# A fused graph and state-space stage on one core: another order of its units, remainders by TensorE, small operations off VectorE, no pair sums on GpSimd

## The chip, the cores and the metric

One core of a Trainium2 chip runs the whole program in one launch. The metric is the device time in microseconds (us). In what follows PE is TensorE (PEld its weight loads), DVE is VectorE, ACT is ScalarE, POOL is GpSimd and SP is the queue that issues most DMAs.

## The reference

Four graph layers run over 4096 nodes with 128 features, each as `x = layernorm(x + layer(x))`: a graph attention (GAT), a GCN followed by a Mamba scan, a normalised GCN, and an attention that propagates twice. The change touches only the second layer:

```python
h = relu(adj @ x @ gcn_w + gcn_b)
h = (h - mu) * rsqrt(var + EPS) * ln_g + ln_b
xz = h @ w_in                                   # 128 -> 2 * 256
xc, z = xz[:, :256], xz[:, 256:]
u = silu(sum(xpad[k:k+L] * conv_w[:, k] for k in range(4)) + conv_b)
dbc = u @ w_xp                                  # 8 + 16 + 16 columns
dt = softplus(dbc[:, :8] @ w_dt + b_dt)
B, C = dbc[:, 8:24], dbc[:, 24:]
dA = exp(dt[:, :, None] * A); dBu = dt[:, :, None] * B[:, None, :] * u[:, :, None]
hst = dA_t * hst + dBu_t;  y_t = hst @ C_t      # scan over the 4096 nodes, 256 x 16 states
y = (y + u * D_skip) * silu(z)
out = y @ w_out
```

## The kernel before, in words

`build_program` runs five stages one after the other: the attention pass `gat`, `mamba_stage`, `gcn_stage`, and the attention passes `spread` and `mix`. Only `mamba_stage` is changed. It lies between about 312 and 1052 us of the span.

The nodes are cut into 8 chunks of 512. The 256 inner channels are D = 2 tiles of 128 partitions. A chunk has 16 units, one for each state n, so there are 128 units m. For each unit:

- PE `spread(m)` (L1205) brings row n of B to all partitions in PSUM, as a sum of three bfloat16 parts (`bc`).
- DVE `drive(m)` (L1507) multiplies du by it into X[m % 4], and signals `B_used`; then two scans (L1546) run over the 512 nodes, one for each tile.
- ACT `decay(m, d)` (L1397) computes the dA of a scan; a ring of three holds them. After the scans ACT copies the last column to `state` (L1426).
- POOL multiplies the scanned X by C (L1099), which SP loads from memory (L1024) two units ahead.
- PE `add(m - 2)` (L1219) sums X into `ps_y` by a float32 matmul with the identity. In four of the sixteen units (`PAIRED`) POOL first adds two X tiles (L1102), and PE adds only their sum.

Between these units the same engines prepare chunk k = c + 1 and finish chunk c - 1, at fixed unit numbers n written out by hand in each engine's loop. Every engine runs its own queue in order. In the order of the dependencies: PE gathers adj @ x for chunk c + 2 (L1125), ACT `keep_ax` (L1295), PE `hidden` (L1135, L1137, the bias by a one-row matmul), ACT `relu` (L1302), DVE `moments_h` (L101 to L106), POOL `h_power` (L1072), DVE `offset_h` (L1481), ACT `normalize_h` (L1308), PE `turn`, ACT `keep_hT`, PE `project_x`, ACT `keep_x` (L1332), `first_tap` (L1340) and `next_tap` (L1347) with POOL `add_tap` (L1080), ACT `keep_u` (L1360, Silu), PE `low_rank` (L1186), ACT `keep_rows` (L1365, L1368), PE `times` (L1196), ACT `keep_dt` (L1380, L1381) and `logs` (Exp L1386, Ln L1388), POOL `inputs` (L1085, L1088), which gives dt and du of the next chunk. The three parts of B and C are made by DVE `rest` (L1487), ACT `mid_part` (L1375) and DVE `low_part` (L1493). For the chunk before: DVE `readout` (L1513) of ps_y with silu(z), PE `output` (L1149), DVE `residual` (L1518), `moments_x`, POOL `x_power` (L1076), DVE `offset_x` (L1527), ACT `normalize_x` (L1315). PE `project_z` (L1178) and ACT `keep_z` (L1355, Silu) give silu(z). All the small matmuls share one PSUM bank, `work`.

The core of PE's loop, in which the add stands ahead of the spread:

```python
                if m >= LAG:
                    add(m - LAG)
                if m + 1 < UNITS:
                    spread(m + 1)
                if c + 2 < STEPS:
                    gather(c + 2, n, False)
```

Of the kernel before, what the change touches and what calls it, by code (L numbers as in the profile page):

```python
# [26 lines left out]
P = 128  # L27
# [821 lines left out]
def mamba_stage(nc, kept, dram):  # L849
# [11 lines left out]
    PAIRED = (1, 3, 5, 11)  # L861
    DT0 = PARTS * ROWS

# [4 lines left out]
    with Arena(nc, "mamba") as a:  # L868
# [9 lines left out]
        w_dt, gcn_b, ones = w_rows[DT0:DT0 + RANK, :], w_rows[0:1, 0:P], w_rows[0:1, P:2 * P]  # L878
# [14 lines left out]
        bc_rest = ax  # L893
        h = a.sb("h", [P, BLOCKS, FEAT], F32)
        dbc = h[:, :, :].rearrange("p b f -> p (b f)")
# [36 lines left out]
        h_nb_ready = a.sem("h_nb_ready")  # L932
# [12 lines left out]
        bc_hi = a.sem("bc_hi")  # L945
        bc_low = a.sem("bc_low")
        bc_mid = a.sem("bc_mid")
        bc_split = a.sem("bc_split")
# [14 lines left out]
        paired = a.sem("paired")  # L963
# [6 lines left out]
        x_nb_ready = a.sem("x_nb_ready")  # L970
# [27 lines left out]
        def _(sp):  # L998
# [3 lines left out]
            sp.dma_start(gcn_b, dram["gcn_b"]).then_inc(w_loaded, 16)  # L1002
# [51 lines left out]
        def _(pool):  # L1054
            pool.memset(half[:, :], -0.5).then_inc(consts, 1)
            pool.memset(ones, 1.0).then_inc(consts, 1)
            pool.memset(xc[:, :, CHUNK:], 0.0).then_inc(consts, 1)
            pool.memset(state[:, :, :], 0.0).then_inc(consts, 1)
            pool.wait_ge(consts, 4)
# [9 lines left out]

            def h_power(k):  # L1070
                pool.wait_ge(h_var, k + 1)
                pool.tensor_tensor(h_rstd[:, :, 1], h_rstd[:, :, 0], half[:, 0:BLOCKS], ALU.pow).then_inc(h_root, 1)  # L1072

            def x_power(c):
                pool.wait_ge(x_var, c + 1)
                pool.tensor_tensor(x_rstd[:, :, 1], x_rstd[:, :, 0], half[:, 0:BLOCKS], ALU.pow).then_inc(x_root, 1)  # L1076
# [17 lines left out]
            for m in range(UNITS):  # L1094
# [21 lines left out]
        def _(pe):  # L1116
# [13 lines left out]
            def hidden(k):  # L1130
                pe.wait_ge(ax_ready, k + 1)
                if k > 0:
                    pe.wait_ge(dt_taken, D * k)
                for b in range(BLOCKS):
                    pe.matmul(work[:, b * P:(b + 1) * P], ax[:, b * P:(b + 1) * P], gcn_w[:, :],  # L1135
                              start=True, stop=False)
                    mm = pe.matmul(work[:, b * P:(b + 1) * P], ones, gcn_b, start=False, stop=True)  # L1137
                mm.then_inc(h_done, 1)

            def output(c, before):  # L1140

                pe.wait_ge(y_ready, c + 1)
                if before is not None:
                    pe.wait_ge(h_relu, before + 1)
                else:
                    pe.wait_ge(sz_ready, D * (c + 1))
# [6 lines left out]
            def turn(k):  # L1153
                pe.wait_ge(h_norm, k + 1)
                if k >= 2:
                    pe.wait_ge(o_used, k - 1)
# [12 lines left out]
            def project_z(c, d):  # L1169

                if d == 0:
                    if c + 1 < STEPS:
                        pe.wait_ge(xc_ready, D * (c + 2))
                    else:
                        pe.wait_ge(o_used, c)
                else:
                    pe.wait_ge(sz_ready, D * c + d)
# [3 lines left out]
            def low_rank(k):  # L1181
                pe.wait_ge(u_ready, D * (k + 1))
                if k > 0:
                    pe.wait_ge(sz_ready, D * k)
# [5 lines left out]
            def times(k, d):  # L1190
                if d == 0:
                    pe.wait_ge(dbc_ready, k + 1)
                    pe.wait_ge(bc_low, k + 1)
# [4 lines left out]

            def spread(m):
                c, n = divmod(m, STATE)  # L1200
                if n == 0:
                    pe.wait_ge(bc_split, c + 1)
# [5 lines left out]
            def add(m):  # L1208
# [9 lines left out]
                for d in range(D):  # L1218
                    mm = pe.matmul(ps_y[:, d, :], ident[:, :], X[m % XRING][:, d, :],  # L1219
                                   start=(n == (1 if 1 in PAIRED else 0)), stop=(n == STATE - 1))  # L1220
# [11 lines left out]
            pe.wait_ge(consts, 4)  # L1232
# [15 lines left out]
            times(0, 1)  # L1248
            spread(0)
# [654 lines left out]
```

## Time and profile before

| | |
|---|---|
| median of 3 runs | 1759.5 us (1757.72 to 1760.84) |
| profiled execution, its own time | 1759.47 us |
| its span | 1757.9 us |
| mean granted TensorE clock | 0.888 |
| busy, share of the span | PE 79%, PEld 53%, DVE 67%, ACT 57%, POOL 32% |

The profile is one execution seen by the hardware. A group of the view by line gives, after the bar, the busy time in us and the mean ns of one instruction, and after the second bar the time for which the engine stood idle just before them, with what ended it. In a timeline, a row is a start in us, a duration, the engine and line, the operation, the count, and in brackets the idle time before it. The granted clock is 1 at 2.4 GHz and 0.5 at 1.2 GHz; a mean between them is a mixture in time.

### The profile page before, as it was taken

The numbers are of one execution on the slowest core, as the hardware profiler recorded it, in microseconds if no ns is written. First come the engines' busy times: TensorE is split into PE (matmuls) and PEld (weight loads), VectorE is DVE, ScalarE is ACT, GpSimd is POOL, SyncE is SP. The second block draws the span as 40 slices with busy tenths as digits, with TensorE's granted clock in tenths as the row PEclk, the third lists the DMA queues.
The fourth block names the chain that finished last, engine by engine and source line by source line (L and its number), as shares of the span: only waits on it lengthen the run. The fifth ranks groups of instructions, "written<-read, shape, count | busy, mean of one in ns | idle before, by whom it ended". The sixth has DMA issues, their size and how long they took to land. (4 is left out here: it accounts for less than half of the span.)

```text
span 1757.9 us, 25569 instructions
## 1 busy us (share of the span) xinstructions
PE 1390.5 (79%) x8484; PEld 924.8 (53%) x8484; DVE 1169.4 (67%) x2164; ACT 1002.0 (57%) x1797; POOL 558.9 (32%) x296
## 2 busy tenths in 40 slices
PE   5798898748777777776877656996699997699996
PEld 5687787313323333333332223553478886578885
DVE  3864676228787878787887953232867676768786
ACT  1876685246464646474747321000688884788874
POOL 1011000248686767676777740111000000000000
PEclk9899999868898888888878688998799999799998
DMA  8999600201221212121212216553111010221221
GB/s 113 112 115 115 76 25 18 69 23 56 54 62 49 60 54 60 49 61 54 61 54 60 66 48 176 161 161 101 38 30 30 24 30 19 62 53 35 54 54 31
DMA packets 153475, 113.08 MB, mean 64 GB/s; under 512 B 8057, under 2 KB 131906, under 8 KB 153154
## 3 DMA queue, kind: packets, MB, share of 16 engines
q1 hardware_dynamic: 118498, 89.25, 18.2%
q0 software_dynamic: 34864, 23.07, 12.6%
q8 instruction: 26, 0.43, 0.1%
q14 instruction: 39, 0.32, 0.1%
q10 hardware_dynamic: 48, 0.02, 0.0%
HBM read 135.08 MB, written 10.78 MB: 83 GB/s over the span
## 5 line engine op out<-in xcount | busy, mean ns | idle before, releaser
L1099 POOL TENSOR_TENSOR mamba_X<-mamba_X,mamba_C 128x1024 f32<-128x1024 f32 x128 | 301.1, 2352 | 181.0 <-ACT mamba_state L1426 180.9
L1546 DVE TENSOR_TENSOR_SCAN mamba_X<-mamba_dA,mamba_state,mamba_X 128x512 f32<-128x512 f32 x256 | 314.1, 1268 | 5.1 <-ACT mamba_dA L1397 2.4
L1219 PE MATMUL mamba_y<-mamba_X,kept_ident 128*128 128x512 f32 x384 | 241.0, 761 | 46.9 <-POOL mamba_X L1102 23.3
L1397 ACT ACTIVATE mamba_dA<-mamba_dt,mamba_A 128x512 f32<-128x512 f32 x256 | 169.7, 681 | 156.0 <-DVE mamba_X L1546 122.0
L439 PE MATMUL gat_bank<-gat_G,gat_m 128*128 128x259 f16 x2048 | 234.2, 278 | 29.3 <-issue 11.3
L439 PE MATMUL spread_bank<-spread_G,spread_m 128*128 128x260 f16 x2048 | 231.9, 276 | 29.8 <-DVE spread_m L641 26.1
L439 PE MATMUL mix_bank<-mix_G,mix_m 128*128 128x256 f16 x2048 | 229.4, 276 | 29.6 <-DVE mix_m L641 25.9
L439 PEld LDWEIGHTS gat_bank<-gat_G,gat_m 128*128 128x128 fp8e4 x2048 | 201.2, 99 | 62.2 <-issue 31.3
L439 PEld LDWEIGHTS mix_bank<-mix_G,mix_m 128*128 128x128 fp8e4 x2048 | 202.2, 99 | 56.8 <-issue 30.9
L439 PEld LDWEIGHTS spread_bank<-spread_G,spread_m 128*128 128x128 fp8e4 x2048 | 199.2, 97 | 62.5 <-issue 31.4
L1507 DVE TENSOR_TENSOR mamba_X<-mamba_du,mamba_B 128x1024 f32<-128x1024 f32 x128 | 153.5, 1199 | 105.9 <-PE mamba_B L1205 54.1
L1219 PEld LDWEIGHTS mamba_y<-mamba_X,kept_ident 128*128 128x128 f32 x384 | 86.3, 240 | 162.7 <-issue 79.9
L478 ACT ACTIVATE spread_m<-spread_s_now,last_s2c 128x512 int8<-128x512 f32 x256 | 161.4, 711 | 17.9 <-PE spread_bank L439 16.9
L478 ACT ACTIVATE mix_m<-mix_s_now,last_s2c 128x512 int8<-128x512 f32 x256 | 161.3, 711 | 16.9 <-PE mix_bank L439 16.7
L478 ACT ACTIVATE gat_m<-gat_s_now,first_s2c 128x512 int8<-128x512 f32 x256 | 160.7, 715 | 10.2 <-PE gat_bank L439 6.9
L1125 PE MATMUL mamba_ax_ps<-kept_adj,mamba_Gx 128*128 128x512 fp8e4 x512 | 138.0, 403 | 32.7 <-DVE mamba_Gx L1466 17.0
L1709 PE MATMUL gcn_ax_ps<-gcn_stage,gcn_Gx 128*128 128x512 fp8e4 x512 | 116.7, 382 | 28.0 <-DMA gcn_stage<-kept_adj 22.5
L1125 PEld LDWEIGHTS mamba_ax_ps<-kept_adj,mamba_Gx 128*128 128x128 f16 x512 | 51.8, 103 | 114.2 <-issue 34.9
L1205 PE MATMUL mamba_B<-mamba_bc,mamba_pick 96*128 96x512 bf16 x128 | 56.3, 440 | 66.9 <-DVE mamba_X L1507 63.5
L1709 PEld LDWEIGHTS gcn_ax_ps<-gcn_stage,gcn_Gx 128*128 128x128 f16 x512 | 49.9, 99 | 84.2 <-issue 31.4
L341 POOL TENSOR_TENSOR mix_rstd<-mix_rstd,mix_half 128x4 f32<-128x4 f32 x8 | 11.8, 1470 | 246.4 <-DVE mix_rstd L106 246.4
L1205 PEld LDWEIGHTS mamba_B<-mamba_bc,mamba_pick 96*128 96x128 bf16 x128 | 13.6, 107 | 136.0 <-DVE mamba_X L1507 88.7
(277 smaller groups left out, 1724.7 us busy)
## 6 DMA issues: line engine op xcount, KB each, us to landing
mamba_C<-scratch_dt SPq DMA_DIRECT2D x128, 256.0 KB, 3.2
gcn_stage<-kept_adj SPq DMA_DIRECT2D x64, 256.0 KB, 2.7
kept_adj<-in_adjT POOLq DMA_DIRECT2D x7, 2048.0 KB, 43.1
spread_xt<-scratch_x SPq DMA_DIRECT2D x12, 256.0 KB, 3.9
mix_xt<-scratch_feat SPq DMA_DIRECT2D x12, 256.0 KB, 4.5
kept_adj<-in_xT SPq DMA_DIRECT2D x2, 1024.0 KB, 8.0
kept_adj<-in_adjT POOLq DMA_DIRECT2D x4, 512.0 KB, 10.6
gat_xt<-in_x SPq DMA_DIRECT2D x8, 256.0 KB, 6.7
```

The source lines that it names most:

```text
L341: pool.tensor_tensor(rstd[:, :, 1], rstd[:, :, 0], half[:, :], ALU.pow).then_inc(rstd_ready, 1)
L439: mm = pe.matmul(bank[2 * b + k][:, 0:part_width(k, wide)], mask, Gw[k][:, GROUP * g + t, :], start=(g == 0 and t == 0), stop=(g == GROUPS ...
L478: return act.activation(m2[:, g % RING, t, :].bitcast(I8), s_now[:, :], ACT.Sign, bias=s2c[:, i:i + 1])
L1099: pool.tensor_tensor(x, x, per_tile(C[m % CRING][:, :]), ALU.mult).then_inc(hC_ready, 1)
L1125: mm = pe.matmul(ps_ax[:, :], Gx[:, j, k, :], adj_u8[:, j, nodes(c)].bitcast(F8), start=(j == 0 and k == 0), stop=(j == TILES - 1 and k == 1))
L1205: pe.matmul(ps_B[:, :], pick[:, n:n + 1].broadcast_to([PARTS * ROWS, P]), bc[c % 2][:, :], start=True, stop=True).then_inc(B_spread, 1)
L1219: mm = pe.matmul(ps_y[:, d, :], ident[:, :], X[m % XRING][:, d, :], start=(n == (1 if 1 in PAIRED else 0)), stop=(n == STATE - 1))
L1397: act.activation(dA[:, i % ARING, :], dt[c % 2][:, d, :], ACT.Exp, scale=A[:, d, n:n + 1])\
L1507: dve.tensor_tensor(X[m % XRING][:, :, :], du[c % 2][:, :, :], per_tile(ps_B[:, :]), ALU.mult)\
L1546: dve.tensor_tensor_scan(x[:, d, :], dA[:, i % ARING, :], x[:, d, :], state[:, n, d:d + 1], ALU.mult, ALU.add).then_inc(scanned, 1)
L1709: mm = pe.matmul(ps_ax[:, :], Gx[:, i, k, :], stage8[:, g % SLOTS, t, :], start=(i == 0 and k == 0), stop=False)
```

## The change

`PAIRED` becomes empty, so PE adds all 16 X tiles of a chunk. In PE's loop the spread goes ahead of the add, and most steps get another unit number. The remainders of the three bfloat16 parts are computed by PE (`split_rest`, `split_low`: identity times dbc plus minus-identity times the parts, in `work`) and copied by ACT; DVE's `rest` and `low_part` and ACT's `mid_part` are gone. The bias of `hidden` is one matmul over its three bfloat16 parts. POOL does the epsilon, the power and the offset of both norms; DVE does only the moments. ACT loads a table set that holds both Exp and Ln after each Silu; Silu of u is one instruction over both tiles; z is copied in unit 14 and goes through Silu in unit 15 (`gate`).

```diff
-    PAIRED = (1, 3, 5, 11)
+    PAIRED = ()
+    EXP_LN = "natural_log_exp_and_others"
...
@@ gpsimd
+            def rstd_of(var, var_count, rstd, nb, root, count, offset):
+                pool.wait_ge(var, var_count)
+                pool.tensor_scalar(rstd[:, :, 0], mv[:, :, 1], EPS, None, ALU.add).then_inc(root, 1)
+                pool.tensor_scalar(nb[:, :], mv[:, :, 0], -1.0, None, ALU.mult)
+                pool.wait_ge(root, 2 * count - 1)
+                pool.tensor_tensor(rstd[:, :, 1], rstd[:, :, 0], half[:, 0:BLOCKS], ALU.pow).then_inc(root, 1)
+                pool.wait_ge(root, 2 * count)
+                pool.tensor_tensor(nb[:, :], nb[:, :], rstd[:, :, 1], ALU.mult).then_inc(offset, 1)
...
-                if n == 4 and c > 0:
+                if n == 8 and c > 0:
                     x_power(c - 1)
-                    if n == 2:
+                    if n == 1:
                         h_power(k)
-                    if 7 <= n < 7 + TAPS - 1:
-                        add_tap(k, n - 7)
-                    if n == 14:
+                    if 5 <= n < 5 + TAPS - 1:
+                        add_tap(k, n - 5)
+                    if n == 12:
                         inputs(k)
@@ tensor
+                pe.matmul(work[:, :], pick[:, 0:1].broadcast_to([DT0, P]),
+                          bias[:, :].unsqueeze(1).broadcast_to([DT0, BLOCKS, P]), start=True, stop=False)
...
+            def split_rest(k):
+                pe.wait_ge(dt_taken, D * (k + 1))
+                pe.matmul(work[0:DT0, :], ident[0:DT0, 0:DT0], dbc[0:DT0, :], start=True, stop=False)
+                pe.wait_ge(bc_part, PARTS * k + 1)
+                pe.matmul(work[0:DT0, :], minus[0][:, :], bc[k % 2][:, :], start=False, stop=True).then_inc(rest_done, 1)
+            def split_low(k):
+                pe.wait_ge(bc_part, PARTS * k + 2)
+                pe.matmul(work[0:DT0, :], minus[1][:, :], bc[k % 2][:, :], start=False, stop=True,
+                          skip_group_check=True).then_inc(rest_done, 1)
...
+                if m + 1 < UNITS:
+                    spread(m + 1)
                 if m >= LAG:
                     add(m - LAG)
-                if m + 1 < UNITS:
-                    spread(m + 1)
```

In PE's loop the steps then stand at these units (before in brackets): skip 2 (3), hidden 0 (1), turn 3 (4), project_x 4 and 5 (5 and 6), output 6 (2), low_rank 9 (11), times 10 and 11 (12 and 13), split_rest 12, split_low 13, project_z 14 and 15 (9 and 10). In ACT's loop:

```diff
@@ scalar
             def keep_u(k):
                 act.wait_ge(tap_added, (TAPS - 1) * (k + 1))
-                for d in range(D):
-                    act.activation(u[:, d, :], conv[k % 2][:, d, :], ACT.Silu).then_inc(u_ready, 1)
+                act.activation(u, conv[k % 2][:, :, :], ACT.Silu).then_inc(u_ready, 1)
+                act.preload_act_table_set(EXP_LN)
+            def keep_z(c):
+                if c > 0:
+                    act.wait_ge(o_done, c)
+                act.wait_ge(z_done, D * c + 1)
+                act.activation(sz[:, 0, :], work[:, :], ACT.Copy).then_inc(z_kept, 1)
+            def gate(c):
+                act.drain()
+                act.activation(sz[:, 0, :], sz[:, 0, :], ACT.Silu)
+                act.wait_ge(z_done, D * c + 2)
+                act.activation(sz[:, 1, :], work[:, :], ACT.Silu).then_inc(sz_ready, 1)
+                act.preload_act_table_set(EXP_LN)
...
+                if n == 0 and k < STEPS:
+                    keep_ax(k)
                 if m + 1 < UNITS:
                     for d in range(D):
                         decay(m + 1, d)
                 act.wait_ge(scanned, D * (m + 1))
                 act.activation(state[:, n, :], X[m % XRING][:, :, CHUNK - 1], ACT.Copy).then_inc(h_ready, 1)
+                if k < STEPS:
+                    if n == 0:
+                        relu(k)
+                    if n == 2:
+                        normalize_h(k)
+                    if n == 3:
+                        keep_hT(k)
+                    if n in (4, 5):
+                        keep_x(k, n - 4)
+                        first_tap(k, n - 4)
+                    if 5 <= n < 5 + TAPS - 1:
+                        next_tap(k, n - 5)
+                    if n == 8:
+                        keep_u(k)
+                    if n == 9:
+                        keep_rows(k)
+                if n == 9 and c > 0:
                     normalize_x(c - 1)
                 if k < STEPS:
+                    if n in (10, 11):
+                        keep_dt(k, n - 10)
+                    if n == 10:
+                        first_part(k)
                     if n == 11:
+                        logs(k)
                     if n in (12, 13):
+                        next_part(k, n - 11)
+                if n == 14:
+                    keep_z(c)
+                if n == 15:
+                    gate(c)
@@ vector
-                if c > 0:
-                    if n == 1:
+                if n == 1:
+                    if k < STEPS:
+                        moments_h(k)
+                    if c > 0:
                         readout(c - 1)
-                    if n == 3:
-                        residual(c - 1)
-                    if n == 4:
-                        moments_x(c - 1)
-                    if n == 5:
-                        offset_x(c - 1)
...
+                if n == 7 and c > 0:
+                    residual(c - 1)
+                    moments_x(c - 1)
@@ sync
-                if n == 12 and c + 1 < STEPS:
+                if n == 9 and c + 1 < STEPS:
                     store_C(c + 1)
-                if n == 6 and c > 0:
+                if n == 10 and c > 0:
                     store_x(c - 1)
```

## Rows read from the trace of the kernel before

**Rows 1.** Windows: at the borders of four chunks, and around one add.
```profile
384.90:465.20 80.30, 61.97 (x165) 25.24 (x165) 64.79 (x61) 46.86 (x84) 58.48 (x26) 0.82 0.17 50
...
718.00:803.40 85.40, 64.37 (x185) 26.77 (x185) 68.99 (x73) 48.36 (x88) 60.59 (x28) 0.84 0.19 56
...
888.70:969.70 81.00, 57.65 (x120) 23.56 (x120) 67.94 (x72) 48.40 (x88) 60.45 (x28) 0.77 0.20 59
969.70:1038.20 68.50, 43.31 (x85) 18.01 (x86) 60.94 (x59) 26.81 (x52) 46.62 (x21) 0.72 0.22 69
...
722.90:726.40 3.50, 3.50 (x6) 1.20 (x5) 1.20 (x2) 0.90 (x2) 2.25 (x2) 0.50 0.33 76
```

**Rows 2.** Groups by line of DVE in the middle chunk, 718.0 to 803.3 us.
```profile
L1507 DVE TENSOR_TENSOR mamba_X<-mamba_du,mamba_B 128x1024 f32<-128x1024 f32 x16 | 19.2, 1199 | 13.1 <-PE mamba_B L1205 7.7 <-POOL mamba_du L1088 5.4
L1493 DVE TENSOR_TENSOR mamba_bc<-mamba_ax,mamba_bc 32x512 bf16<-32x512 f32 x1 | 2.4, 2429 | 0.0
L1527 DVE SCALAR_TENSOR_TENSOR mamba_x_nb<-mamba_mv,mamba_x_rstd 128x4 f32<-128x4 f32 x1 | 1.7, 1716 | 0.0
L106 DVE TENSOR_SCALAR mamba_h_rstd<-mamba_mv 128x4 f32<-128x4 f32 x1 | 1.4, 1387 | 0.1
...
L1481 DVE SCALAR_TENSOR_TENSOR mamba_h_nb<-mamba_mv,mamba_h_rstd 128x4 f32<-128x4 f32 x1 | 1.1, 1120 | 0.0
...
L106 DVE TENSOR_SCALAR mamba_x_rstd<-mamba_mv 128x4 f32<-128x4 f32 x1 | 0.7, 731 | 0.1
L1487 DVE TENSOR_TENSOR mamba_ax<-mamba_work,mamba_bc 96x512 f32<-96x512 f32 x1 | 0.7, 686 | 2.4 <-ACT mamba_bc L1368 2.4
```

**Rows 3.** Timeline of DVE in that chunk: four of its drives.
```profile
765.38 1.19 DVE L1507 TENSOR_TENSOR mamba_X<-mamba_du,mamba_B 128x1024 f32<-128x1024 f32 x1
...
768.99 1.20 DVE L1507 TENSOR_TENSOR mamba_X<-mamba_du,mamba_B 128x1024 f32<-128x1024 f32 x1
...
776.62 1.22 DVE L1507 TENSOR_TENSOR mamba_X<-mamba_du,mamba_B 128x1024 f32<-128x1024 f32 x1 [3.94 <-PE mamba_B L1205]
...
802.11 1.22 DVE L1507 TENSOR_TENSOR mamba_X<-mamba_du,mamba_B 128x1024 f32<-128x1024 f32 x1 [5.39 <-POOL mamba_du L1088]
```

**Rows 4.** Timeline of PE in that chunk, at the lower and at the full clock.
```profile
722.95 3.62 PE L1219 MATMUL mamba_y<-mamba_X,kept_ident 128*128 128x512 f32 x4
726.36 0.63 PE L1205 MATMUL mamba_B<-mamba_bc,mamba_pick 96*128 96x512 bf16 x1
...
760.47 0.38 PE L1205 MATMUL mamba_B<-mamba_bc,mamba_pick 96*128 96x512 bf16 x1
...
761.56 1.88 PE L1219 MATMUL mamba_y<-mamba_X,kept_ident 128*128 128x512 f32 x4
763.27 0.38 PE L1205 MATMUL mamba_B<-mamba_bc,mamba_pick 96*128 96x512 bf16 x1
```

**Rows 5.** Groups by line of ACT in that chunk.
```profile
L1397 ACT ACTIVATE mamba_dA<-mamba_dt,mamba_A 128x512 f32<-128x512 f32 x32 | 21.1, 681 | 18.4 <-DVE mamba_X L1546 13.6 <-POOL mamba_dt L1085 4.8
L1347 ACT ACTIVATE mamba_dt<-mamba_xc,mamba_cvec 128x512 f32<-128x512 f32 x6 | 4.0, 712 | 2.2 <-POOL mamba_du L1080 2.2
L1426 ACT ACTIVATE mamba_state<-mamba_X 128x2 f32<-128x2 f32 x16 | 3.2, 198 | 3.8 <-DVE mamba_X L1546 3.8
...
L1355 ACT ACTIVATE mamba_sz<-mamba_work 128x512 f32<-128x512 f32 x2 | 1.2, 598 | 1.0 <-PE mamba_work L1178 1.0
```

**Rows 6.** Timeline of ACT in that chunk: the logs (Exp, table, Ln).
```profile
788.67 1.06 ACT L1386 ACTIVATE mamba_du<-mamba_du 128x1024 f32<-128x1024 f32 x1
789.78 1.28 ACT L1388 ACT_TABLE_LOAD   x1
791.08 1.06 ACT L1388 ACTIVATE mamba_du<-mamba_du 128x1024 f32<-128x1024 f32 x1
```

**Rows 7.** Groups by line of POOL in that chunk.
```profile
L1102 POOL TENSOR_TENSOR mamba_X<-mamba_X 128x1024 f32<-128x1024 f32 x4 | 9.4, 2347 | 0.3
...
L1072 POOL TENSOR_TENSOR mamba_h_rstd<-mamba_h_rstd,mamba_half 128x4 f32<-128x4 f32 x1 | 1.0, 1020 | 0.1
```

More of the change, by code:

```diff
@@ L877, in mamba_stage @@
         w_rows = a.sb("w_rows", [P, D * P], F32)
-        w_dt, gcn_b, ones = w_rows[DT0:DT0 + RANK, :], w_rows[0:1, 0:P], w_rows[0:1, P:2 * P]
+        w_dt, bias_in = w_rows[DT0:DT0 + RANK, :], w_rows[0:DT0, 0:P]
+        bias = a.sb("bias", [DT0, P], BF16)
+        minus = [a.sb(f"minus{k}", [DT0, DT0], BF16) for k in range(PARTS - 1)]
         cvec = a.sb("cvec", [P, 2 + D * (TAPS + 3)], F32)
@@ L1349, in next_tap @@
                 last.then_inc(tap_ready, 1)
-            def keep_z(c, d):
-                if d == 0 and c > 0:
-                    act.wait_ge(o_done, c)
-                act.wait_ge(z_done, D * c + d + 1)
-                act.activation(sz[:, d, :], work[:, :], ACT.Silu).then_inc(sz_ready, 1)
             def keep_u(k):
                 act.wait_ge(tap_added, (TAPS - 1) * (k + 1))
-                for d in range(D):
-                    act.activation(u[:, d, :], conv[k % 2][:, d, :], ACT.Silu).then_inc(u_ready, 1)
+                act.activation(u, conv[k % 2][:, :, :], ACT.Silu).then_inc(u_ready, 1)
[10 more added lines that the diff above has]
+                act.activation(sz[:, 1, :], work[:, :], ACT.Silu).then_inc(sz_ready, 1)
+                act.preload_act_table_set(EXP_LN)
             def keep_rows(k):
@@ L1365, in keep_rows, with first_part, next_part @@
                 act.activation(dbc[0:DT0 + RANK, :], work[0:DT0 + RANK, :], ACT.Copy).then_inc(dbc_ready, 1)
+            def first_part(k):
+                act.wait_ge(dbc_ready, k + 1)
                 if k >= 2:
                     act.wait_ge(B_spread, STATE * (k - 1))
-                act.activation(bc[k % 2][:, :], work[0:DT0, :], ACT.Copy).then_inc(bc_hi, 1)
-            def mid_part(k):
-                act.wait_ge(bc_low, k + 1)
-                mid = slice(ROWS, 3 * ROWS)
-                for p in range(1, PARTS):
-                    part = slice(p * ROWS, (p + 1) * ROWS)
-                    last = act.activation(bc[k % 2][part, :], bc_rest[part, :], ACT.Copy)
-                last.then_inc(bc_mid, 1)
+                act.activation(bc[k % 2][:, :], dbc[0:DT0, :], ACT.Copy).then_inc(bc_part, 1)
+            def next_part(k, p):
+                act.wait_ge(rest_done, (PARTS - 1) * k + p)
+                act.activation(bc[k % 2][:, :], work[0:DT0, :], ACT.Copy).then_inc(bc_part, 1)
             def keep_dt(k, d):
@@ L1470, in _ @@
                 dve.tensor_scalar(D_diag[:, d, :], ident[:, :], d_skip[:, d, :], None, ALU.mult)
+            dve.tensor_copy(bias[:, :], bias_in)
+            dve.wait_ge(minus_zero, PARTS - 1)
+            for k in range(PARTS - 1):
+                there = slice((k + 1) * ROWS, DT0)
+                dve.tensor_scalar(minus[k][:, there], ident[0:DT0, there], -1.0, None, ALU.mult)
+            dve.drain()
+            dve.tensor_tensor(bias_in, bias_in, bias[:, :], ALU.subtract)
+            dve.drain()
+            for k in range(1, PARTS):
+                part = slice(k * ROWS, (k + 1) * ROWS)
+                dve.tensor_copy(bias[part, :], bias_in[part, :])
+            dve.drain()
+            part = slice(2 * ROWS, 3 * ROWS)
+            dve.tensor_tensor(bias_in[part, :], bias_in[part, :], bias[part, :], ALU.subtract)
+            dve.drain()
+            dve.tensor_copy(bias[part, :], bias_in[part, :])
             dve.wait_ge(A_exp, 1)
@@ L1473, in _, with moments @@
             dve.drain().then_inc(w_ready, 1)
+            def moments(y, var_ready):
+                for b in range(BLOCKS):
+                    dve.bn_stats(stats[:, b, :], y[:, b, :])
+                dve.drain()
+                for b in range(BLOCKS):
+                    last = dve.bn_aggr(mv[:, b, :], stats[:, b, :])
+                last.then_inc(var_ready, 1)
             def moments_h(k):
                 dve.wait_ge(h_relu, k + 1)
[L1477 to L1494 removed]
+                if k >= 3:
+                    dve.wait_ge(x_offset, k - 2)
+                moments(h, h_var)
             def drive(m):
```

193 lines of the change are left out of this document (71 added, 122 removed).

## The prediction

> **What bounds the kernel now.** The profiled run took 1759.47 us with a span of 1757.9 us; the median of the three timed runs is 1759.5 us, so I make the sum against 1759.5 and need no correction. I first looked at the shares of busy time by slice and at the chain of waits. The chain only names the last attention pass (its pieces all lie after 1495 us), so it says nothing of the changed stage. The stage has to be read by itself. Its loop of 128 units runs from the first scan at 384.9 us to the end of the last at 1038.2 us, and the windows cut at the chunk borders [rows 1] show eight chunks: 80.3 us, one of 82.2, four of 85.3 to 85.4 (one of these stands there), 81.0 and 68.5, 653.3 us in all. (Columns: window, its length, then busy us of PE, PEld, DVE, ACT and POOL with counts, clock, DMA.) VectorE (DVE) is busy 69.0 of 85.4 us in a middle chunk. PE has 64.4, GpSimd (POOL) 60.6 and ScalarE (ACT) 48.4 us. No engine is full; DVE sets the pace and loses 16.4 us per chunk.
>
> Which waits? The groups by line [rows 2] say: in front of its 16 drives (L1507) DVE stands 13.1 us, 7.7 for PE's spread of B and 5.4 for du from GpSimd; in front of L1487 it stands another 2.4 us for ScalarE. The timeline [rows 3] shows what an undisturbed unit costs: drive at 765.38, next drive at 768.99, 3.61 us. Sixteen of them are 57.8 us. It also shows the two large holes: 3.94 us before the drive at 776.62, and 5.39 us at the chunk border (802.11).
>
> PE is the engine behind the first of them [rows 4]. Between one spread and the next (760.47 to 763.27) lie a gather and an add, 2.80 us, of which the add (761.56 to 763.27) is 1.71; the other 1.09 are five one-pass matmuls of 512 columns, 0.22 each. The add at 722.95 takes 3.41 us up to the spread at 726.36: the granted clock there is 0.50, the lower level of 1.2 GHz [rows 1], where a unit costs about 5.6 us, 2.0 more than DVE needs. In program order the spread stood behind that add, and DVE waited.
>
> **The change, part by part.**
>
> *DVE loses small work.* Per chunk L1493 (2.4), L1527 (1.7), L106 twice (1.4 and 0.7), L1481 (1.1) and L1487 (0.7) go: 8.0 us [rows 2]. That a 128x4 operation takes 1.1 to 1.7 us shows what they paid beside GpSimd. Nothing comes in their place on DVE inside the loop. 69.0 - 8.0 = 61.0, and with 0.4 us of gaps the floor of a middle chunk becomes 61.4 us.
>
> *GpSimd loses the pair sums*: 4 x 2.35 = 9.4 us per chunk [rows 7]. It gains three tiny operations per norm. The trace shows no 128x4 multiply there. The bounds are nothing and the power's 1.02 us [rows 7]; I take 0.6 with its semaphore, 3.6 us per chunk. GpSimd then has about 60.6 - 9.4 + 3.6 = 55 us of work, hidden while chunks are longer than that.
>
> *PE gains adds.* Four more units per chunk are summed by PE: 4 x 1.71 = 6.8 us. The remainders come too: one float32 matmul of 512 columns (half an add, 0.86) and two in bfloat16 (0.22 each). The bias in one matmul instead of four takes some back. My total for a new chunk at full clock: 16 x 2.80 = 44.8; ten float32 matmuls of 512 columns (skip, both projections, low rank, times) 8.6; the remainders 1.3; sixteen of 128 columns at a quarter, 3.4, and the bias 0.2. That is 58.3 us, below the 61.4 us of DVE. If the clock is low for the whole chunk it is 117 us.
>
> *ACT*: Exp and Ln share one table. The four loads of 1.28 us per chunk (one for Silu, one back, one each way in the logs) remain four (two Silus, two preloads), but none lies inside the logs any more [rows 6], so the logarithm is ready about 2.6 us sooner after its input. In rows 6 the load starts as Exp ends, and Ln follows the load at once: the switch costs 1.28 us. The Trainium skill (ScalarE: Activation LUTs, What ACT_TABLE_LOAD costs) puts a drain of some 1.38 us on each switch besides; by it the logs would gain 5.3 us and each Silu would cost more, which would add some 5 us to a chunk. The trace has no such gap, and my sum does without it. ACT gets one copy (keep_z, 0.6) and merges two Silus. Its sum stays near 48 us.
>
> *The order.* The spread goes ahead of the add. Logs come two units earlier, and GpSimd's two inputs operations (L1085, L1088, each the size of a product, 2.35) start after unit 12's product instead of unit 14's. They end about 13 to 14 units into the chunk. The 5.4 us at the border should go. What is late next? I walked the queues for one chunk with the durations of the rows and found four places.
>
> (a) The border. After the last scan ACT does: 0.5 to be released (an estimate), state 0.2, Silu table 1.28, two Silus 1.2, table back 1.28, keep_ax 0.6, first decay 0.68 [rows 5]: 5.7 us. DVE covers drive, two scans, drive: 4.8. So 0.9 late. Besides, the gate waits for the second z projection, on PE behind an add whose product stands behind the inputs operations on GpSimd (4.7 us): up to 2.7 us. I take 3.5 in all.
> (b) keep_u in unit 8: from the last tap 1.28 + 1.06 + 1.28 + 0.68 = 4.3 us before the next decay, and GpSimd's tap additions (2.35 each between products) set its start. Before, the like cost 6.3 us of DVE (3.94 + 2.40) [rows 2, 3]. I take 2.5.
> (c) Units 5 and 11. A unit leaves ACT 3.61 - 1.56 = 2.05 us beside two decays and the state. Unit 5 brings keep_x and three taps, 0.6 + 3 x 0.71 = 2.7 [rows 5]; unit 11 brings two evictions at about 0.69 and 2 x 1.06 = 3.5. Together 2.1 us too much, and ACT recovers 2 us in a light unit: 2.0.
> (d) PE late at the low clock after its own idle stretches, one or two units of 5.6 instead of 3.61: 3.5, where 7.7 is lost now.
>
> Sum 11.5, so 61.4 + 11.5 = 72.9, say 73 us. Bounds: none of the four (61.4), or all that is lost now (16.4, plus 61.4 gives 78).
>
> *The queues passed.* SP's store of C moves from unit 12 to 9. It waits for keep_rows, and behind it stands the load of C for two units on, which itself waits for GpSimd's product: no loss. The store of x moves to unit 10 behind normalize_x, likewise. PE's low_rank waits in unit 9 for keep_u with the spread behind it; that is in (b).
>
> *The ends.* Before the loop the longer chain of the norm on GpSimd costs 3 x 0.6 less the two DVE steps, 1.3; the remainders through PE and ACT in place of DVE cost about what the two missing table loads give; a shorter bias gives 1. After the loop 1.3 again. Together 2 us, between 0 and 6.
>
> **The sum.** Chunk 0 has no readout, residual or x norm (3.2 us less) and no gate ahead of it: 68.5. Chunks 1 to 6: 6 x 73 = 438. Chunk 7 has no next chunk to prepare: before 68.5 with 60.9 busy; less L106 and L1527 (2.4) and some of its wait for PE: 64. Loop 570.5 against 653.3, 82.8 gained, 2 back: 1759.5 - 80.8 = 1678.7, so 1679 us. In general the time is 1108.2 plus the loop.
>
> **Rivals.**
> 1. *PE becomes the pace.* Before, the granted clock was 0.84 in a middle chunk and 0.77 in chunk 6 [rows 1]. At 0.84, 58.3 us of PE work take 69.4, and since PE stands still for the border, for y's readout and for keep_u (an estimate from the walk above: together some 8 to 10 us) a chunk takes 80. With 75, 5 x 80, 75, 66 the loop is 616: 1724 us. For it: in-order waits stay. Against: PE waits less, and slow stretches make it busier. The Trainium skill (TensorE: Matmul & The Clock Gate, HAM oscillation) holds that idle gaps between bursts drop the clock, again and again; by that rule this rival happens. The trace agrees that it falls after idling: 1.2 GHz after the border.
> 2. *The chain through GpSimd and ACT stays.* Taps, inputs and their products in a queue delay keep_u, gate and state by as much as today: 78 us a chunk, 74, 468, 64: 606, so 1714 us.
> 3. *Nearly all stalls vanish*: 66 us a chunk, 63 + 396 + 62.5 = 521.5: 1630 us. For it: most are only just late.
> 4. *Slower.* PE at the low clock most of the chunk, now with all 16 adds. It decides from a mean clock of 58.3 / 85.3 = 0.68 down; at 0.64 chunks 1 to 5 take 92 us, the others 85, 82 and 68: 695, so 1803 us. Against: chunk 7 at 0.72 and chunk 6 at 0.77 [rows 1] are the lowest, and they have the least PE work.
> 5. *No change*: what leaves DVE turns into equal waits, because PE or ACT are the true pace. Against: DVE's undisturbed units show that both keep up at 3.61 us. 1759.
>
> **How the numbers follow.** Chances: forecast 0.56 (its own range, with chunks of 69 to 77 us, is 1655 to 1703), rival 1 0.14, rival 2 0.11, rival 3 0.07, rival 4 0.08, rival 5 0.04. The range of 8 in 10 reaches down half way to rival 3 (chunks of 68, 1645) and over rivals 1 and 2 up to 1730. A difference of 0.2% (3.5 us) is about what can be told from no change. Faster 0.88, same 0.04, slower 0.08.
>
> **What would show it.** In the windows at the new chunk borders: middle chunks near 73 us, DVE busy near 61, PE busy over 60, clock at 0.9 or more. No L1102-like pair sum. Before the drives less than 1 us of wait for du; the wait for the spread under 4 us a chunk; some wait of the scans for the decays, of which the waits above now hold none, of 5 to 8 us: that is where the stalls should move. The prediction is wrong if the mean clock falls below 0.84, or if decays are late by over 10 us a chunk because the in-order ACT queue waits for PE.

## The result, and the profile after

The changed kernel takes 1637.18 us (median of 4 runs, 1636.86 to 1644.72), the one before 1758.61 us on the same chip (1756.06 to 1760.84). The ratio is 0.9318, interval 0.9292 to 0.9344: 121.4 us faster. The forecast was 1679, and the time lies 8 us below the low end of the range.

The profiled execution of the changed kernel took 1644.72 us, with a span of 1643.1. These are its windows at the chunk borders, as in [rows 1]:

```profile
384.90:448.20 63.30, 55.19 (x164) 23.26 (x165) 58.10 (x56) 43.12 (x79) 46.65 (x24) 0.96 0.19 55
...
654.90:722.80 67.90, 60.19 (x199) 26.81 (x198) 61.16 (x68) 48.42 (x89) 52.44 (x30) 1.00 0.23 71
...
790.60:858.50 67.90, 52.30 (x138) 22.27 (x137) 61.24 (x66) 48.28 (x89) 52.34 (x30) 0.93 0.23 70
858.50:920.90 62.40, 42.81 (x111) 17.74 (x110) 58.88 (x57) 27.18 (x55) 40.83 (x21) 0.98 0.29 85
```

The eight chunks are 63.3, 69.6, 67.8, 69.3, 67.9, 67.8, 67.9 and 62.4 us. A middle chunk was 85.4 and is 67.9; DVE is busy 61.2 of it, within 0.2 us of the 61.0 worked out. The whole loop, and what follows it:

```profile
384.90:920.90 536.00, 454.07 (x1396) 198.16 (x1397) 483.85 (x509) 360.35 (x661) 401.68 (x218) 0.98 0.24 70
920.90:1643.10 722.20, 608.75 (x4856) 482.89 (x4854) 432.71 (x1096) 408.03 (x725) 43.24 (x49) 0.93 0.23 65
```

The loop went from 653.3 to 536.0 us. The two profiled executions are 114.8 us apart (1759.47 and 1644.72), so the whole gain lies in the loop, 117.3 us, and outside it this execution took some 2.5 us longer. The granted clock in the loop is 0.98, where the windows of before have 0.84, 0.77 and 0.72 [rows 1]. "1108.2 plus the loop" gives 1644.2, against 1644.72 for this execution; the other three took some 7.5 us less.

DVE's groups by line in the middle chunk stand against [rows 2]:

```profile
L1590 DVE TENSOR_TENSOR_SCAN mamba_X<-mamba_dA,mamba_state,mamba_X 128x512 f32<-128x512 f32 x33 | 40.6, 1270 | 5.6 <-ACT mamba_dA L1434 5.2
L1558 DVE TENSOR_TENSOR mamba_X<-mamba_du,mamba_B 128x1024 f32<-128x1024 f32 x17 | 20.3, 1196 | 1.0 <-PE mamba_B L1228 1.0
```

In front of the drives 13.1 us have become 1.0, and no du is waited for. What is left has moved to the scans, which wait 5.2 us for ACT's decays. DVE's timeline shows where, in brackets as in [rows 3]:

```profile
658.37 1.22 DVE L1558 TENSOR_TENSOR mamba_X<-mamba_du,mamba_B 128x1024 f32<-128x1024 f32 x1 [0.97 <-PE mamba_B L1228]
661.30 2.46 DVE L1590 TENSOR_TENSOR_SCAN mamba_X<-mamba_dA,mamba_state,mamba_X 128x512 f32<-128x512 f32 x2 [1.71 <-ACT mamba_dA L1434]
...
685.81 2.46 DVE L1590 TENSOR_TENSOR_SCAN mamba_X<-mamba_dA,mamba_state,mamba_X 128x512 f32<-128x512 f32 x2 [0.69 <-ACT mamba_dA L1434]
...
700.00 2.46 DVE L1590 TENSOR_TENSOR_SCAN mamba_X<-mamba_dA,mamba_state,mamba_X 128x512 f32<-128x512 f32 x2 [1.61 <-ACT mamba_dA L1434]
...
711.97 2.46 DVE L1590 TENSOR_TENSOR_SCAN mamba_X<-mamba_dA,mamba_state,mamba_X 128x512 f32<-128x512 f32 x2 [1.18 <-ACT mamba_dA L1434]
```

If a unit is counted from its own scans to those of the next, these waits end unit 0 (the border; unit 0's scans start at 654.95), unit 6, unit 9 (behind keep_u) and unit 12 (behind the logs). ACT's timeline tells what held the decays at the border and at keep_u:

```profile
654.11 1.28 ACT L1394 ACT_TABLE_LOAD   x1
655.40 0.63 ACT L1394 ACTIVATE mamba_sz<-mamba_sz 128x512 f32<-128x512 f32 x1
658.09 0.60 ACT L1396 ACTIVATE mamba_sz<-mamba_work 128x512 f32<-128x512 f32 x1 [2.06 <-PE mamba_work L1190]
658.70 1.28 ACT L1397 ACT_TABLE_LOAD   x1
660.00 0.60 ACT L1328 ACTIVATE mamba_ax<-mamba_ax_ps 128x512 f32<-128x512 f32 x1
660.49 1.29 ACT L1434 ACTIVATE mamba_dA<-mamba_dt,mamba_A 128x512 f32<-128x512 f32 x2
...
694.87 1.28 ACT L1382 ACT_TABLE_LOAD   x1
696.81 1.06 ACT L1382 ACTIVATE mamba_xc<-mamba_du 128x1024 f32<-128x1024 f32 x1 [0.66 <-POOL mamba_du L1091]
697.88 1.28 ACT L1383 ACT_TABLE_LOAD   x1
```

At the border the gate's second Silu waited 2.06 us for the second z projection. PE's timeline at the next border shows why that is late (GpSimd's, in the same order, stands under it):

```profile
719.29 0.38 PE L1228 MATMUL mamba_B<-mamba_bc,mamba_pick 96*128 96x512 bf16 x1
...
722.16 1.98 PE L1242 MATMUL mamba_y<-mamba_X,kept_ident 128*128 128x512 f32 x4 [2.50 <-POOL mamba_X L1110]
```

```profile
715.03 2.34 POOL L1096 TENSOR_TENSOR mamba_dt<-mamba_dt,mamba_du 128x1024 f32<-128x1024 f32 x1
717.45 2.35 POOL L1099 TENSOR_TENSOR mamba_du<-mamba_dt,mamba_xc 128x1024 f32<-128x1024 f32 x1
719.76 4.66 POOL L1110 TENSOR_TENSOR mamba_X<-mamba_X,mamba_C 128x1024 f32<-128x1024 f32 x2
```

The product stands behind the two inputs operations, the add waits for it, and the projection is queued behind the add. A z projection needs neither. Two of GpSimd's new small operations, by line (order as in [rows 7]):

```profile
L1076 POOL TENSOR_SCALAR mamba_h_rstd<-mamba_mv 128x4 f32<-128x4 f32 x1 | 0.2, 233 | 0.1
...
L1081 POOL TENSOR_TENSOR mamba_h_nb<-mamba_h_nb,mamba_h_rstd 128x4 f32<-128x4 f32 x1 | 0.2, 201 | 0.1
```

### The profile page after: what moved, and what is told of

Read it like the earlier page. It is cut to its first block and busy times, and to the rows that moved or that the text cites. A ratio compares the mean times of both kernels' runs of the same rounds, so it can differ in the third digit from the quotient of the medians.

```text
span 1643.1 us, 25746 instructions
## 1 busy us (share of the span) xinstructions
PE 1370.2 (83%) x8588; PEld 925.4 (56%) x8588; DVE 1115.1 (68%) x2124; ACT 1001.2 (61%) x1796; POOL 492.9 (30%) x313
## 5 line engine op out<-in xcount | busy, mean ns | idle before, releaser
L1590 DVE TENSOR_TENSOR_SCAN mamba_X<-mamba_dA,mamba_state,mamba_X 128x512 f32<-128x512 f32 x256 | 314.3, 1269 | 37.8 <-ACT mamba_dA L1434 34.8
L1242 PE MATMUL mamba_y<-mamba_X,kept_ident 128*128 128x512 f32 x512 | 250.8, 613 | 30.2 <-POOL mamba_X L1110 20.0
L1242 PEld LDWEIGHTS mamba_y<-mamba_X,kept_ident 128*128 128x128 f32 x512 | 98.0, 195 | 116.9 <-issue 72.9
L1136 PE MATMUL mamba_ax_ps<-kept_adj,mamba_Gx 128*128 128x512 fp8e4 x512 | 132.9, 392 | 20.1 <-DVE mamba_Gx L1507 16.8
L1228 PE MATMUL mamba_B<-mamba_bc,mamba_pick 96*128 96x512 bf16 x128 | 49.9, 390 | 56.6 <-DVE mamba_X L1558 55.9
## 6 DMA issues: line engine op xcount, KB each, us to landing
kept_adj<-in_adjT POOLq DMA_DIRECT2D x7, 2048.0 KB, 42.6
```

Source lines behind the costliest of these rows:

```text
L1136: mm = pe.matmul(ps_ax[:, :], Gx[:, j, k, :], adj_u8[:, j, nodes(c)].bitcast(F8), start=(j == 0 and k == 0), stop=(j == TILES - 1 and k == 1))
L1228: pe.matmul(ps_B[:, :], pick[:, n:n + 1].broadcast_to([PARTS * ROWS, P]), bc[c % 2][:, :], start=True, stop=True).then_inc(B_spread, 1)
L1590: dve.tensor_tensor_scan(x[:, d, :], dA[:, i % ARING, :], x[:, d, :], state[:, n, d:d + 1], ALU.mult, ALU.add).then_inc(scanned, 1)
```

## The experiments

All ratios are to the kernel before on the same chip (1758.4 to 1760.0 us). "Slower than the changed kernel" is a difference of two medians; taken from the ratios instead, these differences come out up to 5 us otherwise. The loop in the profiled executions is a second measure. What lies outside it hardly differs between these kernels, yet it ranges from 1100.8 to 1107.1 us over the sixteen profiles, and the changed kernel's is the longest. By the loop alone (536.0 us as changed) the first four parts below cost 21.7, 17.5, 22.8 and 42.6 us.

### One part of the change taken back

**Four pair sums on GpSimd again.**
```diff
-    PAIRED = ()
+    PAIRED = (1, 3, 5, 11)
```
(The start flag of the sum goes to unit 1 with it, and the skip to unit 3.)

> The changed kernel with the four pair sums on GpSimd again (and skip in unit 3, as before). Theory 1, DVE is the pace and GpSimd's chain of taps and products was what the pair sums delayed: GpSimd gets 9.4 us more per chunk, 62 us of 68, and the sums of units 5 and 11 stand in front of the taps and of the inputs operations. A middle chunk goes from 67.9 to 71 to 73 us, 1665 to 1680 us. Theory 2, the gain came from PE being busier and so at the full clock: the clock of the loop falls from 0.98 to below 0.9 and a chunk to over 73 us. If GpSimd had room all along: 1637 to 1645 us.

Measured: 1659.29 us, 0.9427 (0.9411 to 0.9443), 22 us slower than the changed kernel and 6 us under the first theory's range. Its middle chunk, within that theory's 71 to 73 us:

```profile
665.00:736.80 71.80, 58.36 (x183) 24.36 (x182) 61.26 (x67) 48.34 (x89) 61.69 (x34) 0.95 0.23 67
```

GpSimd is busy 61.7 us instead of 52.4, all of it beside DVE's unchanged 61.3, and DVE now waits 3.6 us for spreads and 6.4 for decays. No engine is full. That the products and inputs, on which the adds and the next chunk wait, come later in GpSimd's queue is the likely cause; it was not followed row by row.

**The add ahead of the spread again.**
```diff
-                if m + 1 < UNITS:
-                    spread(m + 1)
                 if m >= LAG:
                     add(m - LAG)
+                if m + 1 < UNITS:
+                    spread(m + 1)
```

> The changed kernel with the add ahead of the spread again, all else as changed. Theory 1: at the full clock the add (1.71 us) and the spread fit into the 2.4 us of the two scans, so only units in which PE is late pay, some 1.5 to 3 us per chunk: 1650 to 1660 us. Theory 2, the spread behind the add was the main stall (7.7 us a chunk before): 5 to 8 us per chunk, 1675 to 1700 us.

Measured: 1658.73 us, 0.943 (0.941 to 0.945), 21.5 us slower. The wait for the spread grows from 1.0 to 6.8 us in a middle chunk of 70.8, and that for the decays falls from 5.2 to 1.6: a later drive gives ACT time to catch up, so not all of it is added. The time lies in the range of the first theory, though the spread's wait grew by as much as the second had it.

**Without the preloaded table set**, so that Exp and Ln load their tables one by one.
```diff
-                act.preload_act_table_set(EXP_LN)
```
(all three places)

> The changed kernel without the three explicit loads of the table set with Exp and Ln: two more loads lie inside the logs in unit 11. Theory 1: ACT is already late there (1.2 us before the scan of unit 12), so 2.6 us more go straight to DVE: 2.5 us in seven chunks, 1653 to 1658 us. If ACT had room in unit 11: 1637 to 1641 us.

Measured: 1665.38 us, 0.947 (0.9454 to 0.9486): 28 us, more than either theory gave. A load of 1.28 us stands between Exp and Ln, and one more before the next decays, which delays inputs and products; the middle chunk is 73.2 and its decays are waited for 8.8 us.

**Five small operations on DVE again**, of the sizes that were taken off it, into tensors that nobody reads.
```diff
+                if (n == 2 and k < STEPS) or (n == 4 and c > 0):
+                    dve.tensor_scalar(spare4[n - 2][:, :], half[:, :], EPS, None, ALU.add)
+                if (n == 3 and k < STEPS) or (n == 5 and c > 0):
+                    dve.scalar_tensor_tensor(spare4[n - 2][:, :], half[:, :], -1.0, half[:, :], ALU.mult, ALU.mult)
+                if n == 13 and k < STEPS:
+                    dve.tensor_tensor(spare_bc[:, :], w_in[0:ROWS, :], w_in[0:ROWS, :], ALU.subtract)
```

> The changed kernel with four 128x4 operations and one 32x512 tensor_tensor (two SBUF inputs) on DVE again in the units they had, on spare tiles that nobody reads: their cost alone (L1487's 0.7 us is not put back). Theory 1, DVE is the pace: the 7.3 us they took before come back less what falls into the 6.6 us of stalls, 4 to 7 us per chunk, 1670 to 1690 us. Rival, they only took the place of waits: within 5 us of 1637.

Measured: 1683.82 us, 0.9582 (0.956 to 0.9604), 46.6 us slower. DVE's groups by line in its middle chunk of 74.9 us:

```profile
L1605 DVE TENSOR_SCALAR mamba_spare<-mamba_half 128x4 f32<-128x4 f32 x2 | 3.5, 1728 | 0.0
L1607 DVE SCALAR_TENSOR_TENSOR mamba_spare<-mamba_half 128x4 f32<-128x4 f32 x2 | 3.4, 1719 | 0.0
L1609 DVE TENSOR_TENSOR mamba_spare_bc<-mamba_w_in 32x512 bf16<-32x512 f32 x1 | 2.5, 2464 | 0.0
```

That is 9.4 us of DVE, more than the 7.3 us that these five took in the kernel before. The chunk grows by 7.0, while the waits for spreads and decays shrink from 6.2 to 4.9: DVE's own work is the pace, and about three quarters of what is put on it is paid. This run prices these operations at this length; as the last section shows, the length itself comes from GpSimd's products beside them.

**All four at once.** What is left of the change is the order, the remainders on PE and the bias in one matmul.

> The changed kernel with all four parts back at once: pair sums on GpSimd, the add ahead of the spread, no explicit table set, and the five DVE operations on spare tiles. What is left of the change is the new unit numbers, the remainders and the bias on PE and the norms' arithmetic on GpSimd. One by one the four cost 22, 22, 28 and 47 us, 119 together. If they are independent: 1755 us, and the order alone is worth nothing. If they overlap (each fills waits of the others): 1710 to 1735 us, and the order is worth 25 to 50 us by itself. I lean to the second, since each one alone leaves stalls at the same places.

Measured: 1699.17 us, 0.9661 (0.9635 to 0.9687). One by one the four cost 22 + 21.5 + 28 + 47 = 119 us, together 62; by the loop 105 and 57. They are not terms of a sum. That each alone makes late what the others have brought to just in time is my reading of it. The rest of the change is worth 60 us without them, with DVE busy 68.5 us in a middle chunk of 75.1, nearly as before.

**All four, and the inputs in unit 14 again.**

> d1_all_back with GpSimd's inputs operations behind unit 14's product again. In d1_all_back a middle chunk takes 75.2 us against 85.4 before, and there is no wait for du at the border. If the earlier inputs are most of what the order gives: the border wait returns (5.4 us before) and the chunk goes to 79 to 81 us, 1725 to 1740 us. If the gain lies in the middle of the chunk (keep_u, the parts through PE): as c3_inputs14, 2 to 3.5 us per chunk, 1712 to 1722 us.

Measured: 1724.7 us, 0.9799 (0.9771 to 0.9827), 25.5 us more. DVE waits 3.9 us for du at the border of its middle chunk. So of those 60 us the earlier inputs make about 25; the other 35 (the other unit numbers, the remainders and the bias on PE, the norms on GpSimd) were not taken apart further.

**The inputs alone in unit 14**, the rest as changed.
```diff
-                    if n == 12:
+                    if n == 14:
                         inputs(k)
```

> The changed kernel with GpSimd's two inputs operations behind unit 14's product instead of unit 12's, all else as changed. They then end near 1.5 units later than the first decay and drive of the next chunk need them. Theory 1: the border stall for du and dt comes back in part, 2.5 to 5 us at each of seven borders: 1655 to 1670 us. Rival, dt and du have a unit or more of margin even so: 1637 to 1642 us.

Measured: 1653.83 us, 0.9395 (0.9368 to 0.9422), 17 us slower. DVE's waits in the loop have one new line (its columns: who waits, for whom, us in total, how often, us of the longest):

```profile
DVE mamba_X L1558 <- POOL mamba_du L1099: 27.2, 7, 3.9
```

The loop took 547.6 us, so of these 27.2 us only 11.6 are paid there: the waits for spreads (13.0 us in the changed kernel's loop) fall to 2.3, and those for decays from 34.8 to 29.2.

### One part of it added to the kernel before

**No pair sums**, **the spread ahead of the add**, and **both**, each with the edit above the other way round.

> The kernel before with no pair sums, nothing else changed. Theory 1: GpSimd gets 9.4 us of room per chunk and PE 6.8 us more work, ahead of the spread. Units 1 to 5 run at the low clock before, where an add costs 3.4 us, so more waits for the spread eat what the taps gain: 1740 to 1765 us. Theory 2, more PE work keeps the clock up: mean granted clock in the loop 0.9 or more and 1700 to 1730 us.

> The kernel before with the spread ahead of the add, nothing else changed. Most of the 7.7 us of waits for the spread in a middle chunk are at units 1 and 11; the one at unit 11 (3.9 us) is behind project_z, not behind an add, and stays. Theory 1: 2 to 4 us per chunk, 1725 to 1745 us. Theory 2, the order of spread and add is the main part: 6 to 8 us per chunk, 1695 to 1710 us.

> The kernel before with both: no pair sums and the spread ahead of the add. Theory 1: the two help each other, since the adds no longer stand ahead of the spread: 1710 to 1735 us. The rest of the gain (about 80 us) must then come from the unit numbers, the DVE work and the remainders.

Measured: 1767.17 us, 1.0035 (1.0021 to 1.0048); 1764.34 us, 1.0026 (1.0014 to 1.0038); 1760.82 us, 1.0001 (0.9989 to 1.0014). The second and third came out above every time expected of them, the first just above its range. Two parts worth about 20 us each in the changed kernel are worth nothing here, or less. DVE's groups by line of the third:

```profile
L1507 DVE TENSOR_TENSOR mamba_X<-mamba_du,mamba_B 128x1024 f32<-128x1024 f32 x16 | 19.2, 1200 | 8.0 <-POOL mamba_du L1088 5.4 <-PE mamba_B L1205 2.5
...
L1487 DVE TENSOR_TENSOR mamba_ax<-mamba_work,mamba_bc 96x512 f32<-96x512 f32 x1 | 0.7, 687 | 5.7 <-ACT mamba_bc L1368 5.7
```

Against [rows 2] the spread's 7.7 us are down to 2.5, but L1487 waits 5.7 instead of 2.4, du its 5.4 as before, and the rest stands before the decays: the chunk is 85.4 us again. The wait went to the next dependency of the same old order. PE's granted clock in this chunk is 0.92, where it was 0.84 [rows 1], and the chunk is as long: a higher clock by itself is not what the change gained by.

**The table set in the kernel before.**
```diff
                     keep_z(c, 1)
+                    act.preload_act_table_set("natural_log_exp_and_others")
```
(and after keep_u(0) and ahead of the first Exp)

> The kernel before with the table set for Exp and Ln loaded after the last Silu (and after the first chunk's Silu), nothing else: two loads fewer in the logs, which end 1.3 us sooner, and one less before the next decay. DVE waits 5.4 us per border for du, which follows from the logs: theory 1: 1.3 to 2.6 us at each of seven borders, 1741 to 1750 us. If something other than the logs sets the border: 1757 to 1760 us.

Measured: 1746.6 us, 0.9909 (0.9893 to 0.9926), 13 us faster, a middle chunk of 83.3. It pays because it shortens the chain that ends last at the border: the wait for du goes from 5.4 to 3.9 us.

### Is the rest due to PE's work, or to the order in its queue?

**More work for PE in 15 of 16 units of six chunks**: one float32 matmul of 512 columns more.
```diff
                     gather(c + 2, n, False)
+                    if n < STATE - 1:
+                        pe.matmul(ps_ax[:, :], ident[:, :], w_in[:, :], start=False, stop=False)
```

> The changed kernel with one float32 matmul of 512 columns more (identity times w_in) behind the gather in 15 of 16 units of chunks 0 to 5, summed into the gather's bank, so that the computed values change: a probe of PE's room. It costs PE 0.86 us a unit, 12.8 a chunk, which makes 58 + 13 = 71 us of PE work against a chunk of 67.9. Theory 1, PE has some 8 to 10 us of room: PE becomes the pace and a middle chunk goes to 73 to 76 us: 1665 to 1685 us. If PE had more room than I count (real work nearer 50 us): under 1650. If it was PE that set the chunk already: 13 us more in each of six chunks, 1715 us.

Measured: 1672.34 us, 0.9493 (0.9468 to 0.9519), 35 us slower. Its middle chunk:

```profile
675.40:749.40 74.00, 72.24 (x229) 32.82 (x228) 61.71 (x67) 48.09 (x89) 52.43 (x30) 1.00 0.21 65
```

Some 12.8 us of PE work (15 x 0.86, an estimate by half an add) cost 6.1 us a chunk. PE is now full and the pace; in the changed kernel it has 7.7 us of slack, and about 6 of the 12.8 went into that.

**The steps that ACT waits for, ahead of the add.** Nothing is added or removed.
```diff
                     spread(m + 1)
+                if k < STEPS:
+                    if n == 3:
+                        turn(k)
+                    if n in (4, 5):
+                        project_x(k, n - 4)
+                    if n in (10, 11):
+                        times(k, n - 10)
+                if n in (14, 15):
+                    project_z(c, n - 14)
                 if m >= LAG:
                     add(m - LAG)
```
(and gone from their places below)

> The changed kernel with turn, project_x, times and project_z ahead of the add and the gather in their unit, behind the spread. ACT stands still for these results in seven places of a chunk, 0.7 to 2.1 us each, and is then late with the decays. Theory 1: the wait for z at the border (2.1 us) and those of units 5 and 11 go, 2 to 3.5 us per chunk: 1615 to 1625 us. Rival: the adds are then late in their place and the spreads or drives wait: 1635 to 1645 us.

Measured: **1602.64 us**, 0.9107 (0.9085 to 0.9128), better than both kernels, by 34.5 us against the changed one, and more than was expected. Its middle chunk and its loop, and ACT at the border:

```profile
632.20:695.40 63.20, 59.66 (x199) 26.95 (x198) 61.34 (x67) 48.42 (x89) 52.46 (x30) 1.00 0.25 76
...
381.60:881.70 500.10, 448.16 (x1395) 197.93 (x1396) 485.06 (x509) 359.61 (x660) 402.14 (x218) 0.98 0.25 75
```

```profile
695.74 0.63 ACT L1395 ACTIVATE mamba_sz<-mamba_sz 128x512 f32<-128x512 f32 x1
696.28 0.58 ACT L1397 ACTIVATE mamba_sz<-mamba_work 128x512 f32<-128x512 f32 x1
696.87 1.28 ACT L1398 ACT_TABLE_LOAD   x1
```

The 2.06 us in front of the second Silu are gone. The middle chunk is 1.8 us above the floor of 61.4, and the decays' wait in it fell from 5.2 to 1.2 us, the spread's from 1.0 to nothing. Seven short steps a chunk (turn, and two each of project_x, times and project_z), moved past an add that nobody waits for at once, make up 4.7 of the 6.5 us that the changed kernel still lost in a chunk. What each of the seven gives was not tried.

**The same placement in the kernel before**, at its own units, with the spread first.

> The kernel before with the spread ahead of the add and turn, project_x, times and project_z between the two. Theory: in the order before, DVE waits for du at the border and in L1487 for keep_rows; PE's steps are not what these follow from except project_z in units 9 and 10 and times in 12 and 13. 1 to 4 us per chunk less than b2_spread_first: 1730 to 1755 us. Rival, the place of PE's small steps is the general lever: 4 us or more per chunk, under 1730 us.

Measured: 1773.73 us, 1.0084 (1.0054 to 1.0113), slower; the expectation failed. DVE's groups by line:

```profile
L1507 DVE TENSOR_TENSOR mamba_X<-mamba_du,mamba_B 128x1024 f32<-128x1024 f32 x16 | 19.2, 1201 | 13.6 <-PE mamba_B L1205 8.2 <-POOL mamba_du L1088 5.4
...
L1487 DVE TENSOR_TENSOR mamba_ax<-mamba_work,mamba_bc 96x512 f32<-96x512 f32 x1 | 0.7, 686 | 4.1 <-ACT mamba_bc L1368 4.1
```

There du still comes at the border after everything else, and unit 11, behind keep_u, takes 14.7 us. The traces show why it is slower than with the spread alone. The second z projection waits for ACT, which is busy with Silu. With the spread alone PE runs add and gather before that wait (3.18 us of it), and the spread follows the projection at once, at 776.27. Here the projection stands first and waits 5.68 us, the add behind it then takes 3.0 us at a lower clock, the gather follows, and only then comes the spread, at 786.95: DVE waits 6.31 us for it, where it waited 2.72. A step that itself waits must not stand ahead of work that is ready.

## Why the prediction was wrong

The direction and the mechanism were right, and so were the terms that lie on DVE; the sum of the stalls was too large. Step by step:

- **DVE's 61.0 and the floor of 61.4.** Right (61.2 busy). That DVE's work sets the pace is shown by the five operations put back: 7.0 us for 9.4.
- **GpSimd.** The pair sums went as predicted. The small operations take 0.20 to 0.23 us (and the power 1.04), where I took 0.6. GpSimd is busy 52.4, not 55. Of no weight for the time.
- **PE's 58.3.** 60.2 measured, 2 us more, and below DVE as said.
- **du at the border.** Gone as said; putting the inputs back in unit 14 brings a wait of 3.9 us a border back, and 17 us in all (11.6 by the loop).
- **The stalls of 11.5 us.** This is the step that failed, a term that was sized too large, and of its parts (d) above all: the middle chunk has 67.9 - 61.4 = 6.5. (a) The border unit is 6.4 us instead of 3.6, so 2.8 where I took 3.5, by the chain I walked. (b) Unit 9 loses 1.6, not 2.5: ACT ran the table load at 694.87 while the last tap was still out, and the Silu followed at 696.81, so 1.28 us that I had in the chain lay beside the wait. (c) Units 6 and 12 lose 0.7 + 1.2 = 1.9, where I took 2.0. (d) "PE late at the low clock", 3.5, isn't there: the granted clock is 1.00 in this chunk, and the one wait for a spread, 0.97, is part of (a). Of the miss of 5.0 us a chunk, (d) is 3.5, (b) 0.9 and (a) 0.7. The stalls moved where I had said: no wait for du, 1.0 us for spreads (under 4), 5.2 for decays (5 to 8).
- **The clock.** I carried low stretches over from a kernel in which PE stood still for 21.0 of 85.4 us, once for 3.77. Here it stands still for 7.7 of 67.9 us, never for more than 2.50 in the chunk, and the clock stays at 1.00. Rival 1, which kept 0.84 and 80 us, is thereby out, and rival 4 with it. The Trainium skill (TensorE: Matmul & The Clock Gate, HAM oscillation) tells of a clock that drops at each wait for a transfer, and those waits are longer than any standstill of PE in this chunk. So the chunk doesn't speak against the page; my "by that rule this rival happens" took more from it than it says.
- **The table switch.** The load at 658.70 takes 1.28 us and the next activation starts at 660.00. The drain that the Trainium skill names (ScalarE: Activation LUTs, What ACT_TABLE_LOAD costs) is not seen here either.
- **The sum.** The loop was forecast at 570.5 and took 536.0. Of the 34.5 us chunk 0 has 5.2, chunks 1 to 6 have 27.7 (410.3 against 438) and chunk 7 has 1.6. Outside it the forecast was 1108.2 and the profiled execution has 1108.7. Its own 1644.72 is 7.5 above the median, and that completes the distance: 1678.7 - 34.5 + 0.5 - 7.5 = 1637.2. Where the others save these 7.5 us is open. In the profile of the kernel with the steps first, what lies outside the loop is 6.3 us shorter (381.6 + 719.2 against 384.9 + 722.2), half ahead of it and half behind it, with no edit there; so most of the 7.5 may lie there too.
- **The range.** Rival 3 (a chunk of 66 us, 1630) came nearest, and I had given it 0.07. It was not right either: of the 16.4 us lost in a chunk before, 6.5 stayed, where it left 4.6. The low end of the range, 1645, stopped 15 us short of it, though my own bound for the stalls began at nothing.

The parts can't be priced one by one, and the runs say why. Pair sums and spread order are worth about 20 us each in the new order and nothing in the old one, while the rest of the change, without them, is worth 60. In the old order the next chunk's du ends last, and then the logs decide; whatever else is freed only waits there.

## What to carry to other kernels

Price an edit at the wait that ends last: a part that gives nothing in one order can give 20 us in another, so a plan must move the last dependency first (here the next chunk's inputs) and then trim the rest, and its parts should be tried together as well as singly. In an in-order queue look at what short steps, on which other engines wait, stand behind long ones that have slack: moving seven of them past the add, with no work saved, gave 34.5 us here. In the kernel before the same move cost time, because one of the moved steps itself waited and held up what was ready behind it. When stalls shrink, don't carry the clock's low stretches over: forecast the case with the clock at 1.00 as a case of its own.

## What the hardware showed that I had not expected

- A 128x4 operation on DVE takes 1.72 us in this loop and one of 32x512 takes 2.46, while GpSimd runs its 128x1024 products. Outside the loop the kernel before has the same operations at 0.17, 0.16 (L106, L1527) and 0.68 us (L1493). In the run with five of them put back, each of the four 128x4 operations ends within 0.04 us of the product that GpSimd ran beside it (691.17 and 691.15, 696.29 and 696.26, 701.42 and 701.38, 706.53 and 706.51). So such an operation costs what is left of GpSimd's product. On GpSimd itself 128x4 operations take 0.20 to 0.23 us, the power 1.04.
- ACT starts a table load before the wait of its activation is over (694.87, with the input there 1.9 us later), and 0.66 us of the wait were left when the load was over: there it cost nothing.
- PE's clock stayed at 1.00 with PE busy 60.2 of 67.9 us, and also with 72.2 of 74.0; in the kernel before it was 0.84 with 64.4 of 85.4. The last chunks differ more: 0.98 with 42.8 of 62.4 us, against 0.72 with 43.3 of 68.5.
- Without the preloaded set Ln takes a load of 1.28 us and the next Exp another, although one set holds both: with it loaded, Exp and Ln run with no load between them.
